# Three row normalisations by groups inside the filter and edge loops, edge rows gathered ahead of their projection, and two rows per segment-maximum matmul

### What is the reference?

```python
x = _layernorm(x + _L0_gnn_ref(x, adj, ...))   # 8 Euler steps of a diffusion
x = _layernorm(x + _L1_gnn_ref(x, adj, ...))   # attention, masked by adj
x = _layernorm(x + _L2_gnn_ref(x, adj, ...))   # U relu(U^T x W1 + b1) W2 + b2, U: eigenvectors of the Laplacian
x = _layernorm(x + _L3_gnn_ref(x, ...))        # attention along 256 edges (src, dst), 4 heads

# L3, per batch: e = sum(leaky_relu(Xq[src] + Xq[dst]) * a) + log(adj[src, dst] + 1e-8), Xq = x W_lin^T
# attn = softmax of e over the edges that share src; Y = segment_sum(attn * Xv[dst], src); Y W_out^T

def _layernorm(x, axis=-1, eps=1e-05):
    m = jnp.mean(x, axis=axis, keepdims=True)
    v = jnp.var(x, axis=axis, keepdims=True)
    return (x - m) / jnp.sqrt(v + eps)
```

### Which lines change?

`attend` and `filter_spectrum` lose their closing normalisation, and `edge_attend` its own. A new class `RowNorm` does the same by groups of batches: `moments` takes a batch's four statistics on DVE, `close` works out shift and variance of a group on DVE, `root` raises the variance to the power -1/2 and multiplies by the shift on POOL, and `scale` applies both on ACT, one batch at a time, in place.

The normalisation that closes the attention runs ahead of and inside the filter loop (groups of 1, 3, 4, 4 and 4 batches; statistics six batches ahead, scaling two ahead). That of the filter runs two batches behind inside the filter loop, with the last group in the edge stage. The last one runs inside the message loop, two batches behind, and SP stores each batch once it is scaled. The filter's PE reads x in place, without `xs`.

In the edge stage a batch's rows are gathered first, with x itself as the stationary operand and `pick` (`both` and `dst_of` side by side, 512 columns) as the moving one; the gathered rows, already transposed, are then projected. The adjacency pick moves behind the second pass, the logarithm into the loop, `sel` to ACT in four parts. The segment maximum takes two rows per matmul: `ee` is transposed to 32 rows by 512 columns, so a step is two instructions of 512 columns on 32 partitions instead of four of 256 on 64. All three loops are written out.

The diff, cut to its core (semaphores, tiles and the unchanged bodies left out):

```diff
-            norm.scalar(act)
...
+class RowNorm:
+
+
+    def __init__(self, nc, ctx, m, name, groups):
+        self.nc, self.m, self.groups = nc, m, groups
+        self.step, self.var_ready, self.raised, self.root_done, self.normed = sems(
+            nc, ctx, " ".join(name + n for n in ("_step", "_var_ready", "_raised", "_root_done", "_normed")))
+        sb = lambda n, *s: ctx.enter_context(nc.sbuf_tensor(name + n, [P, *s], F32))
+        self.stats, self.col, self.minus_half = sb("_stats", B * C, 6), sb("_col", 5, B * C), sb("_minus_half", B * C)
+
+    def begin(self):
+        self.nc.vector.memset(self.minus_half[:], -0.5)
+
+    def group_of(self, b):
+        return next(g for g, (first, last) in enumerate(self.groups) if first <= b < last)
+
+    def moments(self, dve, b):
+        for c in range(C):
+            t = self.nc.vector.bn_stats(self.stats[:, b * C + c, :], self.m.x[:, b, c, :])
+        t.then_inc(self.step, 1)
+        g = self.group_of(b)
+        if b + 1 == self.groups[g][1]:
+            return g
+
+    def close(self, dve, g):
+        first, last = self.groups[g]
+        v, st = self.nc.vector, self.stats[:, first * C:last * C, :]
+        shift, diff, var = (self.col[:, i, first * C:last * C] for i in range(3))
+        do = Steps(dve, self.step, last + 2 * g)
+        do.land()
+        v.tensor_tensor(shift, st[:, :, 1], st[:, :, 4], ALU.add)
+        v.tensor_tensor(diff, st[:, :, 1], st[:, :, 4], ALU.subtract)
+        do(v.tensor_tensor(var, st[:, :, 2], st[:, :, 5], ALU.add))
+        v.tensor_scalar(shift, shift, -0.5, None, ALU.mult)
+        v.tensor_scalar(var, var, 1.0 / F, 1e-5, ALU.mult, ALU.add)
+        do(v.tensor_tensor(diff, diff, diff, ALU.mult))
+        v.scalar_tensor_tensor(var, diff, 0.25, var, ALU.mult, ALU.add).then_inc(self.var_ready, 1)
+
+    def root(self, pool, g):
+        first, last = self.groups[g]
+        shift, _, var, rstd, bias = (self.col[:, i, first * C:last * C] for i in range(5))
+        pool.wait_ge(self.var_ready, g + 1)
+        self.nc.gpsimd.tensor_tensor(rstd, var, self.minus_half[:, first * C:last * C], ALU.pow).then_inc(self.raised, 1)
+        pool.wait_ge(self.raised, g + 1)
+        self.nc.gpsimd.tensor_tensor(bias, shift, rstd, ALU.mult).then_inc(self.root_done, 1)
+
+    def scale(self, act, b):
+        act.wait_ge(self.root_done, self.group_of(b) + 1)
+        for c in range(C):
+            i, x = b * C + c, self.m.x[:, b, c, :]
+            t = self.nc.scalar.activation(x, x, ACT.Identity, scale=self.col[:, 3, i:i + 1], bias=self.col[:, 4, i:i + 1])
+        t.then_inc(self.normed, 1)
+
...
+def filter_spectrum(nc, m, close):
...
-        norm = Norm(nc, ctx, m, "f_norm")
+        norm = RowNorm(nc, ctx, m, "f_norm", ((0, 1), (1, 4), (4, 8), (8, 12), (12, 16)))
         block = ctx.enter_context(nc.Block())
-        whole = lambda b: m.x[:, b] if isinstance(b, int) else m.x[:, bass.ds(b, 1), :, :].rearrange("p o c f -> p (o c) f")
+
+        @block.gpsimd
+        def _(pool):
+            for g in range(4):
+                norm.root(pool, g)
+            close.root(pool, 0)
+            norm.root(pool, 4)
+            close.root(pool, 1)
+            close.root(pool, 2)
...
-                pe.wait_ge(staged, b + 1)
+            def aggregate(b):
+                pe.wait_ge(norm.normed, b + 1)
                 after(pe, agg_taken, b - 1)
                 for c in range(C):
-                    t = nc.tensor.matmul(aggp[:, u, :], xs[:, u, c, :], m.U[:, c, :], start=(c == 0), stop=(c == C - 1))
+                    t = nc.tensor.matmul(aggp[:, b % 2, :], m.x[:, b, c, :], m.U[:, c, :], start=(c == 0), stop=(c == C - 1))
...
+            norm.scale(act, 0)
+            norm.scale(act, 1)
+            for b in range(B):
                 act.wait_ge(agg_ready, b + 1)
                 after(act, hid_ready, b - 1)
-                nc.scalar.activation(agg[:, u, :], aggp[:, u, :], ACT.Copy).then_inc(agg_taken, 1)
+                nc.scalar.activation(agg[:, b % 2, :], aggp[:, b % 2, :], ACT.Copy).then_inc(agg_taken, 1)
+                if b + 2 < B:
+                    norm.scale(act, b + 2)
                 act.wait_ge(hid_ready, b + 1)
                 after(act, o_ready, b)
                 nc.scalar.activation(hid[:], hidp[:], ACT.Relu, bias=m.w["L2_gnn_b1"][:]).then_inc(hid_taken, 1)
-
-            stage(0, 0)
-            batches(act, batch, B - 1)
-            norm.scalar(act)
+                if b >= 6 and b % 4 >= 2:
+                    done = (b - 6) // 4 * 4 + 2 * (b % 4 - 2)
+                    close.scale(act, done)
+                    close.scale(act, done + 1)
...
+            def look(which, b):
+                g = which.moments(dve, b)
+                if g is not None:
+                    which.close(dve, g)
+
+            norm.begin()
+            close.begin()
+            for b in range(6):
+                look(norm, b)
+            for b in range(B):
                 dve.wait_ge(o_ready, b + 1)
                 after(dve, y_ready, b - 1)
-                v.tensor_tensor(o[:, u], op[:], bias, ALU.add).then_inc(o_taken, 1)
-                if not isinstance(b, int) or b > 0:
-                    finish(b - 1, 1 - u)
-
-            batches(dve, batch, B - 1)
-            finish(B - 1, (B - 1) % 2)
+                v.tensor_tensor(o[:, b % 2], op[:], bias, ALU.add).then_inc(o_taken, 1)
+                if b + 6 < B:
+                    look(norm, b + 6)
+                if b:
+                    finish(b - 1)
+                if b > 1:
+                    dve.wait_ge(y_taken, b - 1)
+                    look(close, b - 2)
+            finish(B - 1)
             dve.wait_ge(y_taken, B)
-            norm.vector(dve)
+            look(close, B - 2)
+            close.moments(dve, B - 1)
...
+ROWS = BH // 2
...
-        norm = Norm(nc, ctx, m, "e_norm")
+        close = RowNorm(nc, ctx, m, "e_close", ((0, 4), (4, 8), (8, 12), (12, 15), (15, 16)))
...
-            nc.gpsimd.tensor_copy(xs[:], m.x[:, 0]).then_inc(staged, 1)
-            with pool.Fori(1, B) as b:
-                pool.wait_ge(xT_ready, b)
-                nc.gpsimd.tensor_copy(xs[:], m.x[:, bass.ds(b, 1), :, :].rearrange("p o c f -> p (o c) f")).then_inc(staged, 1)
+            norm.root(pool, 3)
+            for g in range(5):
+                close.root(pool, g)
 
         @block.sync
         def _(sp):
-            sp.wait_ge(norm.dve_part, 1)
             for b in range(B):
-                if b * C == norm.SPLIT:
-                    sp.wait_ge(norm.act_part, 1)
+                sp.wait_ge(close.normed, b + 1)
...
+            def gather(b):
+                pe.wait_ge(norm.normed, b + 1)
+                after(pe, xg_taken, b - 1)
+                for c in range(C):
+                    t = nc.tensor.matmul(xgp[:, b % 2, :], m.x[:, b, c, :], pick[:, c, :], start=(c == 0), stop=(c == C - 1))
+                t.then_inc(xg_ready, 1)
 
             def project(b):
+                pe.wait_ge(xg_taken, b + 1)
+                after(pe, t_taken, b)
                 after(pe, gath_taken, b)
+                for a in range(2):
+                    for q in range(Q):
+                        t = nc.tensor.matmul(gp[:, a, q * F:(q + 1) * F], xg[:, b % 2, a * E + q * P:a * E + (q + 1) * P],
+                                             wqv[:, a * F:(a + 1) * F], start=True, stop=True)
+                t.then_inc(gath_ready, 1)
+
+            gather(0)
+            for b in range(B):
+                if b < B - 1:
+                    gather(b + 1)
+                project(b)
+                if b == 1:
+                    for q in range(Q):
+                        for c in range(C):
+                            t = nc.tensor.matmul(rp[:, q, :], src_of[:, c, q * P:(q + 1) * P], m.adj[:, c, :],
+                                                 start=(c == 0), stop=(c == C - 1))
+                    t.then_inc(picked, 1)
...
+                    t = nc.tensor.transpose(tp[0:ROWS, h * Q + q, :], ee[:, q, h * ROWS:(h + 1) * ROWS], m.ident[:])
             t.then_inc(eT_ready, 1)
+            pe.wait_ge(sel_ready, 4)
             pe.wait_ge(eT_taken, 1)
-            for j in range(BH // 2):
+            for j in range(ROWS):
                 if j >= 2:
                     pe.wait_ge(erow_taken, j - 1)
-                for u in range(2):
-                    t = nc.tensor.matmul(rp[:, j % 2, u * E:(u + 1) * E], sel[0:BH, 2 * j + u, :], eT[0:BH, :], start=True,
-                                         stop=True)
-                t.then_inc(erow_ready, 1)
+                nc.tensor.matmul(rp[:, j % 2, :], sel[0:ROWS, j, :], eT[0:ROWS, :], start=True,
+                                 stop=True).then_inc(erow_ready, 1)
...
+            for b in range(B):
+                act.wait_ge(xg_ready, b + 1)
                 after(act, gath_ready, b - 1)
-                nc.scalar.activation(qv[:, u], qvp[:], ACT.Copy).then_inc(qv_taken, 1)
-
```

(75 more changed lines are left out.)

156 lines of the change are left out of this document (55 added, 101 removed).

### What does the profiler show before the change?

The page is one execution under the profiler, slowest core; times in us unless marked ns, Lnnn a source line. Parts: engine busy times, 40 slices in busy tenths (PEclk is TensorE's granted clock), DMA queues, the critical chain, the costliest instruction groups (busy, mean ns, idle before and its releaser), DMA issues. The chain is left out here.

```text
span 4024.9 us, 77150 instructions
## 1 busy us (share of the span) xinstructions
PE 2813.9 (70%) x20935; PEld 2105.9 (52%) x20935; DVE 3134.9 (78%) x18070; ACT 866.2 (22%) x3721; POOL 1212.3 (30%) x5211
## 2 busy tenths in 40 slices
PE   5787787777776666665554688879794547668794
PEld 4666666656554554544444554545452326546662
DVE  7888888888888888888886888899899459933464
ACT  1222222222223333333330011101110013221201
POOL 3545545555555555555551111000000000000000
PEclk6555555555555555555555588989897768889868
DMA  1000000000000000000002000000000000000001
GB/s 62 2 2 2 2 2 2 2 2 2 2 2 1 2 2 2 1 1 1 1 1 89 1 1 1 1 1 1 0 1 0 0 0 0 0 0 0 0 0 42
DMA packets 23017, 23.80 MB, mean 6 GB/s; under 512 B 3024, under 2 KB 21328, under 8 KB 22096
## 3 DMA queue, kind: packets, MB, share of 16 engines
q1 hardware_dynamic: 22608, 19.17, 1.5%
HBM read 14.97 MB, written 4.19 MB: 5 GB/s over the span
## 5 line engine op out<-in xcount | busy, mean ns | idle before, releaser
L334 PE MATMUL h_sums<-h_P,ones 128*128 128x60 f32 (+3 forms) x1020 | 315.3, 404 | 244.6 <-DVE h_P L520 166.0
L342 PE MATMUL h_axp<-h_XV,ident 128*128 128x64 f32 x1018 | 337.5, 435 | 183.5 <-POOL h_XV L386 183.5
L804 PE MATMUL d_acc<-d_h,U 128*128 128x512 f32 x1024 | 464.0, 596 | 0.0
L315 PE MATMUL h_sums<-h_parts,ones 128*128 128x19 f32 (+2 forms) x1020 | 315.5, 400 | 189.1 <-DVE h_parts L473 166.4
L334 PEld LDWEIGHTS h_sums<-h_P,ones 128*128 128x128 f32 x1020 | 254.9, 310 | 305.2 <-issue 305.2
L315 PEld LDWEIGHTS h_sums<-h_parts,ones 128*128 128x128 f32 x1020 | 256.7, 312 | 274.9 <-DVE h_parts L473 235.0
L323 PE MATMUL h_axp<-h_XV,x 128*128 128x4 bf16 x11514 | 388.4, 169 | 15.6 <-DVE h_CX L484 15.2
L342 PEld LDWEIGHTS h_axp<-h_XV,ident 128*128 128x128 f32 x1018 | 254.7, 311 | 266.4 <-DVE h_y L558 217.3
L372 POOL TENSOR_TENSOR h_root<-urow,h_halves 128x1 f32<-128x1 f32 x510 | 277.0, 543 | 383.6 <-DVE urow L525 383.6
L323 PEld LDWEIGHTS h_axp<-h_XV,x 128*128 128x128 bf16 x11514 | 362.3, 105 | 32.7 <-DVE h_CX L484 23.4
L804 PEld LDWEIGHTS d_acc<-d_h,U 128*128 128x128 f32 x1024 | 185.5, 191 | 196.9 <-issue 196.9
(11 more groups left out here) (561 smaller groups left out, 6951.8 us busy)
## 6 DMA issues: line engine op xcount, KB each, us to landing
cut<-in_c_cut SPq DMA_DIRECT2D x1, 4608.0 KB, 14.2
x<-in_x SPq DMA_DIRECT2D x16, 256.0 KB, 4.3
out<-x SPq DMA_DIRECT2D x16, 256.0 KB, 3.6
adj<-in_adj SPq DMA_DIRECT2D x1, 1024.0 KB, 5.1
below<-in_c_below SPq DMA_DIRECT2D x1, 1024.0 KB, 7.2
neps<-in_c_neps SPq DMA_DIRECT2D x1, 1024.0 KB, 8.5
UT<-in_c_ramp SPq DMA_DIRECT2D x1, 1024.0 KB, 10.3
same<-in_c_same SPq DMA_DIRECT2D x1, 448.0 KB, 9.8
```

The lines of the kernel that those rows point to most:

```text
L315: nc.tensor.matmul(PS1[:, lo:hi], m.ones[:], parts[:, lo:hi], start=True, stop=True).then_inc(sums_ready, 1)
L334: nc.tensor.matmul(PS2[:, :, T1 * c0:], m.ones[:], P2[:, :, c0:, :].rearrange("p i c t -> p i (c t)"), start=True, stop=True).then_inc(pv_ ...
L342: nc.tensor.matmul(sides(PSE), m.ident[:, r:r + 1].broadcast_to([P, P]), sides(XV[:, cr, 0:2 * RIGHT]), start=True, stop=True).then_inc(ro ...
L804: i = nc.tensor.matmul(acc, m.mixT[:, c, r * P:(r + 1) * P], src[:, :, c, :], start=False, stop=(c == C - 1), skip_group_check=True)
```

### How long did it take before?

| | us |
|---|---|
| median of 3 runs | 4026.35 |
| the profiled execution, device time | 4026.71 |
| its span, first to last instruction | 4024.9 |
| PE busy | 2813.9 (70%) |
| DVE busy | 3134.9 (78%) |
| ACT busy | 866.2 (22%) |
| POOL busy | 1212.3 (30%) |

### Did it help?

Faster: a run takes 1.8% less time than it did.

The changed kernel takes 3955.45 us in the median of four runs (3953.51 to 3956.33), against 4026.97 for the kernel before in the same comparison: a ratio of 0.9818, 95% interval [0.9806, 0.9829]. The gain is 71.5 us, or 1.8%; the prediction said 81.7, and 3945. Its own range, 3930 to 3966, holds the measured time. The profiled execution took 3955.28 us, its span 3953.5.

What follows compares the result with a forecast made beforehand. After attention, PE bounds the filter and gathering loops, PE and DVE alternate in the message loop, and normalisations leave PE resting. Terms -20.7 + 3.5 - 57.3 + 0 + 17.6 - 24.8 = -81.7 took 4026.71 to 3945 us, range 3930 to 3966.

Steps and rivals of the forecast that it cites:

- Attention to filter: Stretch from last attention add to first filter matmul: only batch 0's normalisation stays ahead, 26.42 to 5.7 us, -20.7.
- filter to maximum: Stretch from filter's end to first maximum matmul: normalisation hidden, gather passes of 4.30 us, 149.71 to 92.4 us, -57.3.
- Filter loop: Filter loop, 145.71 us: added statistics and scalings are covered by PE's work, new waits cost +3.5 us (0 to 5).
- the late hid: Filter loop, b = 2, 6, 10: close, pow and scalings make hid 0.4 us late, the next pass another 0.3.
- Rival E: Roots ahead of PE: POOL's pow costs 1.0 us a column, 105 us on top, 4050 us; chance 0.03.
- rival D: Edge gathering doesn't become a PE loop: ACT's bare 1.2 us shows in all 15 passes, 3963 us; chance 0.06.
- Maximum: Segment maximum and sums, 63.61 us: two rows per matmul stream the same columns at clock 0.50, change 0 (-5 to 0).
- Rival A: Segment maximum runs at 2.4 GHz and DVE binds it, 59.6 becomes 48 us, total 3933 us; chance 0.07.
- Message loop: Message loop, 67.19 us: uncovered looks +10.9, closes +3.0, written-out passes -1.5, three clock falls +5.2, sum +17.6 us.
- Rival B: Message loop: the clock falls in every look, 24 us instead of 5.2, total 3964 us; chance 0.12.
- The sign that the prediction gave for a wrong loop: Message loop: a length under 80 or over 100 us would show the forecast wrong.
- End: Stretch after the last add, 39.55 us: most outputs leave earlier, 14.8 us remain, -24.8.

Runs made afterwards that it cites:

- the run with the filler: Against the changed kernel, PE gets unread extra matmuls after projections in message-loop passes 2 to 14, and its loop is written out: 3936.31 us, ratio 0.9781.

### Why was the prediction right, and where it was short?

*Attention to filter* (-20.7, measured -20.95) and *filter to maximum* (-57.3, measured -58.2) came out term by term: in the latter 7.40 us ahead of the first gather (8.1 counted), 80.20 of gathering (79.9) and 3.90 to the first maximum matmul (4.4). A gather pass takes the 4.3 us forecast, here 4.33:

```profile
3722.04 3.60 PE L1783 MATMUL e_xgp<-e_pick,x 128*128 128x512 f32 x8
3726.37 3.60 PE L1783 MATMUL e_xgp<-e_pick,x 128*128 128x512 f32 x8
```

No run undoes the new order of gathering and projecting by itself; that it carries its part of this largest term rests on these lengths.

*Filter loop* (+3.5, measured +3.7) was right in size, and its mechanism in the main. Where the trace of before had only pow at 1 and 4 columns, the line through them held:

```profile
L1595 POOL TENSOR_TENSOR f_norm_col<-f_norm_col,f_norm_minus_half 128x16 f32<-128x16 f32 x3 | 8.7, 2898 | 82.8 <-DVE f_norm_col L1589 82.8
L1595 POOL TENSOR_TENSOR e_close_col<-e_close_col,e_close_minus_half 128x16 f32<-128x16 f32 x3 | 9.0, 3013 | 224.8 <-DVE e_close_col L1589 224.8
L1595 POOL TENSOR_TENSOR e_close_col<-e_close_col,e_close_minus_half 128x12 f32<-128x12 f32 x1 | 2.3, 2267 | 11.8 <-DVE e_close_col L1589 11.8
```

2.90 to 3.01 us for 16 columns, taken as 2.85. With it the late hid was where the prediction put it, in passes 2, 6 and 10 (passes of 9.23, 9.41 and 9.41 us instead of 8.76, 1.8 us in all, 2.1 forecast). One step in it was added wrongly, 8.2 - 7.9 being 0.3 and not 0.4, which would make the term 3.3. The last pass had 1.36 us (1.5 forecast), but that agreement is partly luck. The prediction gave it to ACT's two scalings alone. The rows shown above have the scalings wait 1.38 us for POOL's root of the closing group first, and only with that wait does the copy of `agg` behind them end at 3677.56, just ahead of PE's matmul at 3677.61. (The view names DVE's addition as what ended the rest; by the kernel this matmul waits for ACT's copy.) Rival E is out by the rows of pow, rival D by PE's 79.21 busy of the 80.20 us of gathering.

*Maximum* (0, measured +0.1): the ring of matmul, maximum and release was unchanged, and the run with 64 rows shows that the 0 was no sum of two effects. Rival A (clock 1.0, 12 us less) didn't happen. Its mechanism is real: with 128 rows the stage went to clock 0.97 and DVE became the bound, 13.7 us less, where the prediction had 11.6. What it lacked was its condition. The prediction argued from 64 rows at 0.50 that 32 would not be better, and that was the right row. The Trainium skill (TensorE: Matmul & The Clock Gate, Part 1), which it cited there, has sustained activity open the clock gate. The trace agrees with that for 128 rows (0.97) and disagrees for 32 and 64 (0.50, with PE busy 58.01 of 59.60 and 57.82 of 59.30 us).

*Message loop* (+17.6, measured +29.2): the failed step is the number of clock falls. The rest of the term was right. Without falls the prediction's loop is 67.19 + 10.9 + 3.0 - 1.5 = 79.6 us, and the run with the filler measured 78.63. A fall was priced at 1.7 us, and the fallen passes are 1.5 to 2.6 us longer than 4.77 (or, with a close, 5.8). But it counted three falls, 5.2 us, and there were ten, 17.7 by the passes and 17.9 by the filler run. Its reasoning was that a rest of 2.1 us lies between 1.3 (the 1.08 and 0.2 that it read from the earlier trace rows), which kept the clock, and 3.23, which lost it, and it then counted only the passes with 3.1. Those fell, 3 of 3. Of the other ten, with rests of 1.89 to 1.97, 7 fell. The prediction had bounds of 0 and 24 and no row between; the value that it took had nothing behind it but the choice to count the unknown passes as good, and the middle of the bounds would have been 6 us off instead of 12. Rival B, a fall in every look, was nearer, 6 us too high: 17.7 of its 24. The sign that the prediction gave for a wrong loop, over 100 us, was too wide to catch this: 96.4 lies under it with seven falls more than counted. The Trainium skill has the pattern (TensorE: Matmul & The Clock Gate, HAM oscillation): a loop that comes back to short bursts of matmuls after waits meets the low clock again in each turn and pays for it each time. This trace agrees in part: 10 of the 13 passes pay and 3 don't, and the rests, 1.89 to 2.96 us, are shorter than the waits in the case that the Trainium skill tells there.

*End* (-24.8, measured -26.25): the sum was 1.5 us too long in one step, the last output. The last scalings end at 3944.62 + 6.26 = 3950.88, and the span at 3953.5, 2.6 us later, where the prediction had 3.6 and 0.4. The issues of the changed kernel give a median of 2.2 us from issue to landing, where the earlier trace rows had 3.6 with the outputs in a crowd:

```profile
3944.62 6.26 ACT L1603 ACTIVATE x<-x,e_close_col 128x128 f32<-128x128 f32 x16 [2.78 <-POOL e_close_col L1597]
out<-x SPq DMA_DIRECT2D x16, 256.0 KB, 2.2
```

### What carries over to other kernels?

Work that is free beside a PE loop isn't free in a loop in which PE and another engine take turns: there it is paid with its own time, and again with the clock if it stretches PE's rest. So in such a loop put it where PE is busy (here two exchanged statements, 32 us of loop and end) or issue the next round's input ahead (45 us), before looking for faster instructions. And where a stretch shows a clock of 0.50 with PE busy all the time, look at how many rows its matmuls use.

### What did the runs show of the hardware?

- A segment maximum with the same columns streamed (64 instructions of 512, with 64 rows 128 of 256) ran at a granted clock of 0.50 with 32 rows (PE busy 58.01 of 59.60 us) and with 64 rows (57.82 of 59.30), and at 0.97 with 128 rows, 96 of them zero (37.12 of 45.91). Rows of zeros counted here like rows of data.
- PE's clock fell after rests of 1.89 to 1.97 us in 7 of 10 passes of a loop with 2.9 us of PE work, after 2.88 to 2.96 us in 3 of 3 (38 of 50 and 15 of 15 over five traces of this loop), and it stayed up, 0.97 over the loop, where the rests were 1.0 to 1.2 us. Matmuls whose result nobody reads made that loop 17.9 us shorter.
- POOL's pow grows almost linearly with the columns: 0.54 us for 1, 1.01 for 4, 2.27 for 12, 2.90 to 3.01 for 16 (means of groups; a span on POOL is rough).
